# Four-head latent attention: exponentials over two banks, another deal of first-pass work over the gaps, copies moved head by head

## The diff under test

Each unit's exponential is two instructions, each over two of the four banks, and the count `probs` goes up by two a unit; all who wait for it wait for both. The quad has 9 gaps in place of 10, with another deal of first-pass items; projections get other gaps (`latent` in gap 1, ahead of the first exponential on ScalarE, before in gap 4), `values` and `scores` stand in other places, GpSimd cuts the first unit before it rotates, and VectorE inverts the denominators after gap 3 and shifts the picked scores ahead of the last gap. The copies go head by head, each with a semaphore of its own, the latent one first; a maximum waits for its own head's copies.

```diff
-GAPS = 10
-MAXES_IN_GAP = {LATENT: [0, 1, 1, 1, 2, 2, 2, 3, 2, 2], WINDOW: [0, 1, 1, 1, 1, 2, 2, 3, 2, 3]}
+GAPS = 9
+MAXES_IN_GAP = {LATENT: [0, 1, 1, 2, 2, 2, 2, 2, 4], WINDOW: [0, 1, 2, 2, 2, 2, 2, 2, 3]}
...
-    if g + 1 < NG:
-        kind = "q" if x == LATENT else "win"
-        for part in range(3):
-            gaps[1 + part].append((kind, g + 1, part))
-        if x == LATENT:
-            gaps[4].append(("latent", g + 1))
-        else:
-            gaps[5].append(("ks", g + 1))
+    if g + 1 < NG and x == LATENT:
+        for gap, item in ((1, ("q", g + 1, 0)), (2, ("q", g + 1, 1)), (3, ("q", g + 1, 2)), (1, ("latent", g + 1))):
+            gaps[gap].append(item)
+    elif g + 1 < NG:
+        for gap, item in ((1, ("win", g + 1, 0)), (2, ("win", g + 1, 1)), (3, ("win", g + 1, 2)), (7, ("ks", g + 1))):
+            gaps[gap].append(item)
...
     if x == WINDOW:
-        gaps[4].append(("turn_picked", g))
-        gaps[6].append(("picked", g))
+        gaps[6].append(("turn_picked", g))
+        gaps[8].append(("picked", g))
     rest = maxima(n + 1)
     for gap, count in zip(gaps, MAXES_IN_GAP[x]):
-        gap += rest[:count]
-        rest = rest[count:]
+        now, rest = rest[:count], rest[count:]
+        gap[:] = now[:1] + gap + now[1:]
...
+def exps_count(n, u):
+    return 6 * n + 2 * u + 2
...
-                    for part in range(3):
-                        for j in range(4):
+                    for j in range(4):
+                        for part in range(3):
                             sp.dma_start(to[32 * part:32 * part + 32, j, :], m.stage[k % 2][32 * j:32 * j + 32, part, :]
-                                         ).then_inc(s["moved_q" if kind == "q" else "moved_win"], 16)
+                                         ).then_inc(moved(kind, j), 16)
...
                 for g in range(NG):
+                    move_latent(g)
                     move("q", g)
-                    move_latent(g)
                     move("win", g)
...
                     if n:
+                        values(n - 1, 1, [3], [4, 5], True)
                         values(n - 1, 2, [2], [4, 5], True)
                     fill(2)
                     scores(n, 1, [0, 1])
                     fill(3)
                     scores(n, 1, [2, 3])
+                    values(n, 0, [0], [4], False)
                     fill(4)
-                    values(n, 0, [0], [4], False)
+                    values(n, 0, [0], [5], True)
                     fill(5)
-                    values(n, 0, [0], [5], True)
+                    scores(n, 2, [0, 1])
                     fill(6)
-                    scores(n, 2, [0, 1, 2, 3])
+                    scores(n, 2, [2, 3])
+                    values(n, 1, [1], [4, 5], False)
                     fill(7)
-                    values(n, 1, [1], [4, 5], False)
                     if QUADS[n][1] == LATENT:
                         picked_scores(QUADS[n][0])
                     fill(8)
-                    values(n, 1, [3], [4, 5], True)
-                    fill(9)
...
-                    act.activation(m.probs[u][:, :, 0:cols], X[:, :, 0:cols], ACT.Exp, scale=scale).then_inc(s["probs"], 1)
+                    for j in (0, 2):
+                        act.activation(m.probs[u][:, j:j + 2, 0:cols], X[:, j:j + 2, 0:cols], ACT.Exp, scale=scale
+                                       ).then_inc(s["probs"], 1)
...
-                    take_all(gaps[2])
+                    take_all(gaps[2] + gaps[3])
                     if n:
                         invert(n - 1)
                         turn_back(n - 1)
-                    for gap in range(3, 9):
+                    for gap in range(4, 8):
                         take_all(gaps[gap])
                     if x == LATENT:
                         shift_picked(g)
-                    take_all(gaps[9])
+                    take_all(gaps[8])
...
                 for n, (g, x) in enumerate(QUADS):
+                    cut(n, 0)
                     if g + 1 < NG:
                         rope(n + 2)
-                    cut(n, 0)
```

More of the change, by code:

```diff
@@ L1163, in gaps_of @@
     gaps[0].append(("turn", n))
-    if g + 1 < NG:
-        kind = "q" if x == LATENT else "win"
-        for part in range(3):
-            gaps[1 + part].append((kind, g + 1, part))
-        if x == LATENT:
-            gaps[4].append(("latent", g + 1))
-        else:
-            gaps[5].append(("ks", g + 1))
+    if g + 1 < NG and x == LATENT:
[4 more added lines that the diff above has]
+            gaps[gap].append(item)
     if n == 0:
-        gaps[5].append(("vs",))
-        for t in range(2, NT):
-            gaps[4 + t].append(("window_values", t))
+        for gap, item in ((1, ("window_values", 2)), (5, ("vs",)), (6, ("window_values", 3))):
+            gaps[gap].append(item)
     if x == WINDOW:
-        gaps[4].append(("turn_picked", g))
-        gaps[6].append(("picked", g))
+        gaps[6].append(("turn_picked", g))
+        gaps[8].append(("picked", g))
     rest = maxima(n + 1)
     for gap, count in zip(gaps, MAXES_IN_GAP[x]):
-        gap += rest[:count]
-        rest = rest[count:]
+        now, rest = rest[:count], rest[count:]
+        gap[:] = now[:1] + gap + now[1:]
     return gaps
@@ L1419, in mla_heads @@
         s, used = sems(nc, ctx, "mla", "weights_even weights_odd filled vector_took scalar_took plain nope roped cast "
-                       "moved_q moved_latent moved_win scores probs cut read picked_max picked_shifted picked_exp "
+                       "moved_q0 moved_q1 moved_q2 moved_q3 moved_win0 moved_win1 moved_win2 moved_win3 "
+                       "moved_latent0 moved_latent1 moved_latent2 moved_latent3 scores probs cut read picked_max picked_shifted picked_exp "
                        "picked_sum picked_rden picked_scaled ks_parts num_out den_out rden rden_wide spread "
@@ L1456, in first_k, with moved, wait_all_moved @@
             return (m.K1B if QUADS[n][1] == LATENT else m.KWB)[0:96, :, :]
+        def moved(kind, j):
+            return s[f"moved_{kind}{j}"]
+        def wait_all_moved(engine, kind, times):
+            for j in range(4):
+                engine.wait_ge(moved(kind, j), times)
         def last_max(n):
@@ L1467, in move @@
                     k = 2 * g + (kind == "win")
+                    wait_taken(sp, (kind, g, 2))
                     sp.wait_ge(s["cast"], k + 1)
-                    wait_taken(sp, (kind, g, 2))
                     to = first_q(g) if kind == "q" else m.KWB[0:96, :, :]
@@ L1484, in move_latent @@
                         sp.dma_start(m.K1B[64:96, j, :], m.latent_stage[32 * j:32 * j + 32, :]
-                                     ).then_inc(s["moved_latent"], 16)
+                                     ).then_inc(moved("latent", j), 16)
                 for g in range(NG):
+                    move_latent(g)
                     move("q", g)
-                    move_latent(g)
                     move("win", g)
@@ L1531, in put @@
                         g, x = QUADS[n]
-                        if (j, i) == (0, FIRST_TILES[0]):
-                            pe.wait_ge(s["moved_q"], 16 * 12 * (g + 1))
+                        if i == FIRST_TILES[0]:
+                            pe.wait_ge(moved("q", j), 16 * 3 * (g + 1))
                             if x == LATENT:
-                                pe.wait_ge(s["moved_latent"], 16 * 4 * (g + 1))
+                                pe.wait_ge(moved("latent", j), 16 * (g + 1))
                             else:
-                                pe.wait_ge(s["moved_win"], 16 * 12 * (g + 1))
+                                pe.wait_ge(moved("win", j), 16 * 3 * (g + 1))
                         pe.matmul(bank[:, 0:(i + 1) * P], first_q(g)[:, j, i * P:(i + 1) * P], first_k(n)[:, j, 0:(i + 1) * P],
@@ L1563, in scores @@
                         if 3 * n + u:
-                            pe.wait_ge(s["probs"], 3 * n + u)
+                            pe.wait_ge(s["probs"], exps_count(n, u) - 2)
                         pe.wait_ge(s["roped"], 4 * g + (2 if x == LATENT else 4))
@@ L1581, in picked_scores @@
                 def picked_scores(g):
-                    pe.wait_ge(s["probs"], 6 * g + 3)
+                    pe.wait_ge(s["probs"], exps_count(2 * g, 2))
                     wait_taken(pe, ("ks", g))
@@ L1641, in _ @@
                     fill(8)
-                    values(n, 1, [3], [4, 5], True)
-                    fill(9)
                 n = len(QUADS) - 1
+                values(n, 1, [3], [4, 5], True)
                 values(n, 2, [2], [4, 5], True)
-                pe.wait_ge(s["probs"], 3 * n + 3)
+                pe.wait_ge(s["probs"], exps_count(n, 2))
                 for g in range(NG):
@@ L1672, in take @@
                         if g:
-                            act.wait_ge(s["moved_q" if kind == "q" else "moved_win"], 16 * 12 * g)
+                            wait_all_moved(act, kind, 16 * 3 * g)
```

(4 more changed lines are left out.)

## What the kernel has to compute

```python
q  = concat([nq @ w_dq_nope, rope(nq @ w_dq_rope)])             # 96 per head
k1 = concat([ckv @ w_dk_nope, rope(x @ w_krope) / 16])          # latent branch, rope part shared by the heads
kw = concat([(x @ w_wink)[..., :32], rope((x @ w_wink)[..., 32:])])   # window branch
a1 = softmax(causal(q @ k1.T / sqrt(96))) @ v1
a2 = softmax(q @ ks.T / sqrt(96)) @ vs                          # 32 picked rows, not causal
a3 = softmax(causal(q @ kw.T / sqrt(96))) @ vw
return (g[0] * a1 + g[1] * a2 + g[2] * a3) @ w_proj
```

## The kernel as it stood

| | us |
|---|---|
| median of 3 timed runs (lowest to highest) | 722.56 (720.75 to 722.66) |
| profiled execution, its own time | 722.51 |
| span of that execution (core 6, the slowest) | 720.8 |
| TensorE busy in the whole span | 584.1 |
| a latent quad, 291 to 324 us: TensorE / ScalarE / VectorE / GpSimd busy in 33 us | 28.25 / 8.82 / 14.77 / 7.61 |
| the window quad behind it, 324 to 353 us, the same in 29 us | 26.37 / 9.54 / 14.39 / 7.62 |
| these two stretches' mean granted TensorE clock | 0.90 and 0.88 |

### One profiled run, no edit

One profiled execution on the slowest core, in us unless ns is written; L12 is line 12 of the kernel. 1 busy time (PEld: TensorE's weight loads), 2 busy tenths in 40 slices (PEclk: granted clock), 3 DMA queues, 4 the chain that ended last, 5 costly groups with the idle time before them and its releaser, 6 DMA issues. The chain is left out here.

```text
span 720.8 us, 12345 instructions; the slowest of 8 cores (705.1 to 720.8 us)
## 1 busy us (share of the span) xinstructions
PE 584.1 (81%) x4803; PEld 346.0 (48%) x4817; DVE 375.1 (52%) x967; ACT 284.2 (39%) x518; POOL 103.3 (14%) x113
## 2 busy tenths in 40 slices
PE   6868788896758798889989898767888966599974
PEld 3756454554323344444334344544445536467653
DVE  4657775355724235535444454468653257733346
ACT  2304777544331323314231322346775443134421
POOL 2024002000420204313130421410020000000000
PEclk9997999998876889988989799979999976588885
DMA  9200000001011101010010000000000000200000
GB/s 270 94 1 1 0 2 1 1 1 74 1 41 48 29 2 32 28 31 5 19 26 5 24 2 1 2 0 1 1 2 1 0 1 0 106 2 1 1 0 9
DMA packets 7516, 15.66 MB, mean 22 GB/s; under 512 B 1953, under 2 KB 6433, under 8 KB 7202
## 3 DMA queue, kind: packets, MB, share of 16 engines
q1 hardware_dynamic: 7458, 14.86, 6.8%
HBM read 11.05 MB, written 0.13 MB: 16 GB/s over the span
## 5 line engine op out<-in xcount | busy, mean ns | idle before, releaser
L1785 DVE TENSOR_REDUCE NM<-bank 128x1 bf16<-128x512 f32 (+3 forms) x128 | 59.7, 488 | 87.5 <-PE bank L1540 86.5
L911 DVE TENSOR_REDUCE Qp<-bank 128x1 bf16<-128x128 f32 (+3 forms) x128 | 55.0, 483 | 26.7 <-PE bank L488 26.2
L811 ACT ACTIVATE big<-bank 128x512 f32<-128x512 f32 (+1 forms) x96 | 47.6, 529 | 9.3 <-PE bank L497 8.6
L1715 ACT ACTIVATE probs<-bank 128x2048 f32<-128x2048 f32 x16 | 30.0, 1877 | 33.8 <-PE bank L1575 33.8
L495 PE MATMUL bank<-QB,Q 128*128 128x128 bf16 (+3 forms) x126 | 32.3, 308 | 7.0 <-ACT big L811 6.9
L486 PE MATMUL bank<-Q,QB 128*128 128x128 bf16 (+3 forms) x116 | 30.7, 308 | 5.6 <-DVE Qp L911 3.7
L1538 PE MATMUL bank<-K1B,QB 96*128 96x512 bf16 (+1 forms) x64 | 22.1, 364 | 15.2 <-DVE NM L1785 7.3
L1540 PE MATMUL bank<-maskqkb,identb 128*128 128x128 bf16 x128 | 31.4, 248 | 0.0
L1538 PE MATMUL bank<-KWB,QB 96*128 96x512 bf16 (+1 forms) x64 | 20.1, 340 | 11.6 <-ACT Kp L1680 8.1
L452 PE MATMUL bank<-X,tables_sb 128*128 128x128 f32 x180 | 25.7, 305 | 4.7 <-PEq L628 1.8
L488 PE MATMUL bank<-maskqkb,identb 128*128 128x128 bf16 x128 | 27.6, 226 | 1.8 <-ACT QB L774 0.9
(11 more groups left out here) (435 smaller groups left out, 1325.4 us busy)
## 6 DMA issues: line engine op xcount, KB each, us to landing
weights_sb<-weights SPq DMA_DIRECT2D x1, 4942.0 KB, 22.2
big<-s_weights SPq DMA_DIRECT2D x1, 1856.0 KB, 8.4
QB<-Kp SPq DMA_DIRECT2D x48, 32.0 KB, 1.8
KWB<-Kp SPq DMA_DIRECT2D x48, 32.0 KB, 1.9
big<-m_weights SPq DMA_DIRECT2D x1, 1280.0 KB, 5.9
big<-m_weights SPq DMA_DIRECT2D x2, 640.0 KB, 4.1
tables_sb<-tables SPq DMA_DIRECT2D x1, 665.0 KB, 7.6
K1B<-Kp SPq DMA_DIRECT2D x16, 32.0 KB, 1.9
```

The lines of the kernel that those rows point to most:

```text
L811: act.activation(probs[:, n % 6, UNIT_AT[u]:UNIT_AT[u] + unit_cols(u)], m.ps[2 + (3 * n + u) % 2][:, 0:unit_cols(u)], ACT.Exp, scale=scale ...
L911: dve.tensor_reduce(q_parts[:, 8 * (n // 2) + 2 * i + n % 2, MAX_COL:MAX_COL + 1], max_bank(m, 4 * n + i)[:, 0:(i + 1) * P], AX.X, ALU.max ...
L1715: act.activation(m.probs[u][:, :, 0:cols], X[:, :, 0:cols], ACT.Exp, scale=scale).then_inc(s["probs"], 1)
L1785: done = dve.tensor_reduce(m.NM[:, i, 32 * j:32 * j + 1], bank[:, 0:(i + 1) * P], AX.X, ALU.max, negate=True)
```

## Forecast, written ahead of the run

The prediction took TensorE to bound the quads, losing time in single waits on the ring and a lower clock behind them. 722.6 - 8.1 (waits) - 8 (clock) + 2 (quad-end waits) = about 708.5; predicted 709 us, range 697 to 722.

## On the chip

The kernel takes 697.05 us (median of 4 runs, 686.55 to 712.67) against 722.61 (median of 4, 720.75 to 731.43).

A forecast was written before the change was run, and what follows sets the result against it.

The forecast's parts named there:

- the largest term: Three latent quads with a next group: TensorE's 2.71 us wait for the latent projection's copies goes, 8.1 us in all.
- The window quads' small waits and the opening: Small waits in the window quads and the stage's opening: counted as even, no gain or loss in the sum.
- The latent quads: Three latent quads with a next group: 8.1 us of waits and another 8 us of clock come back.
- the item's new place: Latent projection in gap 1, not 4: ScalarE empties its bank before the first exponential, removing the 2.71 us wait.
- the one counted: Slow stretch of 7.6 us behind the latent projection's wait: if clock stays up, some 2.7 us a quad, 8 in all.
- The split exponential: On ScalarE, one 1.88 us exponential becomes two of 1.02, 0.17 us more a unit; cost put at nothing.
- 4 us on ScalarE: Split exponential's extra ScalarE time: 0.17 us a unit over 24 units, about 4 us, not counted in the sum.
- The wait behind the shift of the picked scores: End of a latent quad: the 1.03 us wait grows by perhaps 0.5, costing 2 us over four quads.
- The strongest way to the other side: VectorE's later inversion keeps the ring full: two 1 us waits a quad plus slow clock, about 726 us; slower 0.14.

## Looking back

### Why the prediction was wrong in size

The forecast was 709 us, 13.6 less than before, in a range of 697 to 722; the ratio of 0.9598 makes it about 29 us less, twice as much. The direction and the mechanism of the largest term were right. The main cause of the outcome is the new deal of items over the gaps: TensorE has ready work where it used to wait for a bank of the ring, and its clock falls less often. With the old copies and all the rest of the change the stage went from 279.7 to 257.2 us, 22.5 of the 30.2 us that the whole change saves there; the copies head by head give the other 7.7.

- **The step that failed** is "The window quads' small waits and the opening I count as even." Together they gave about 18 us. The opening fell from 31.4 to 24.2 us. Sixteen copies were issued one behind the other at about 0.63 us each before the first maximum could start, and TensorE idled 6.38 us for the last of them (6.45 with the old copies in the changed kernel). With one semaphore a head and the latent copies first, seven of them are enough. The three window quads fell from 89.7 to 78.8 us. On core 0 their idle time fell by only 2.7 us (9.0 to 6.3), their busy time by 7.9 at the same work: their granted clock rose from 0.87 to 0.95. Before, waits of 0.81 and 0.72 us stood close together in such a quad, and the clock fell behind them; after, none there is longer than 0.51 us, and the clock does not fall.
- **The latent quads were sized nearly right.** About 8 us of waits and 8 of clock were expected back, less 2 for longer waits at the quads' ends; the three measured 104.3 - 86.4 = 17.9 us less. Moving nothing but the latent projection ahead of the first exponential took 15.5 us off them, and 18.1 off the stage; the time of the whole kernel fell by only 1.2% (ratio 0.9883, 0.9798 to 0.9967), as the two slowest cores took longer outside the stage.
- **But the cause was named too narrowly.** The prediction put that gain down to the item's new place. With that item alone put back into its old gap the changed kernel lost 1.1 us of the stage, and its wait was 0.39 us, not 2.71: ScalarE is as late as ever, but values and maxima stand between. Either of the two, the item's place or the new order around it, removes the wait. Which part of the new order does it was not tried.
- **The clock came back in more places than the one counted.** The stage's granted clock rose from 0.86 to 0.92 on core 0, and busy time fell by 14.0 us with the same matmuls, not by 8. Over the quads the clock fell to its lower level nine times before and four times after. The Trainium skill, "TensorE: Matmul & The Clock Gate", section "A second HAM failure mode: psum-queue depth-cycling", describes a kernel in which short idle times between groups of matmuls, where banks are cycled, made the clock go back and forth between its two levels. The trace agrees in part: fewer waits, fewer falls, and at the end of a latent quad, with its wait of 1.54 us, the four matmuls that turn the row maxima take 0.61 us, against 0.40 at a window quad's end. But on core 4 two of the four falls came 0.1 to 0.2 us ahead of that wait, so the wait alone isn't shown to be their cause.
- **The split exponential costs nothing that shows, as expected.** On ScalarE a pair takes 1.94 us against 1.88, not 2.05. The Trainium skill, "ScalarE: Activation LUTs", section "What ACT_TABLE_LOAD costs", has back-to-back activations overlap by about 93 ns; the trace has 2 x 1.02 - 1.94 = 0.10. The prediction's 4 us on ScalarE also counted all 24 units at this size; eight of them are half as wide (1.02 us before, 1.08 or 1.09 as a pair). With one exponential a unit again the stage took 251.0 us against 249.5, within what the cores differ.
- **The wait behind the shift of the picked scores** was expected to grow by 0.5 us, and did, from 1.03 to 1.54.
- **A loss was not foreseen.** The last stretch, from the last window quad's turn of the maxima to the next layer, grew by 5.5 us: the picked values went to the last gap, GpSimd's join, which adds them to the latent part, waits for them, and the cut that TensorE needs stands behind the join. With the cut put ahead of the join, the stage took 245.8 us, 3.7 less.
- **The strongest way to the other side**, VectorE as a new bottleneck of the ring with two waits of 1 us a quad, did not come: the new waits for VectorE inside the third and fourth quad were 0.20 to 0.46 us, apart from the 1.54 us at a latent quad's end.

### What to carry to other kernels

Where TensorE feeds a small ring of banks that slower engines empty in program order, count for each item how much ready work stands between it and the next use of its bank; in this kernel that was enough to hide an item that came as late as before. A semaphore for each consumer's share of a set of copies lets the first consumer start after its own share, which counts for most at the start of a stage, where nothing else can be done. After such a change look at the last iteration: work that the next one used to hide is bare there, and an in-order engine that waits for a late item holds up what stands behind it.

### What the runs showed of the hardware that was not expected

A copy of 32 KB between two tiles, issued by SyncE, takes about 0.63 us of issue time (12 in 7.50 us, 4 in 2.50), so that in a row of sixteen the issue, some 10 us, is far longer than the 1.9 us from issue to landing of one. And a wait that goes can bring back clock behind the place where it stood, though not on every core: with the latent projection alone moved, the window quads, in which nothing was changed, took 82.6 to 84.8 us on five cores, at a granted clock of 0.94 to 0.97, and 89.2 or 89.3 on three, at 0.88; before, the eight cores took 86.5 to 92.1, at 0.84 to 0.92.
